# A transformer block on eight cores: the order of the query projections, the latent context and the first values ahead of the attention scores

## The chip, the cores and the metric

The program runs on the 8 NeuronCores of one Trainium2 chip, each with one sequence of the batch and no exchange between them. The metric is the device time of the slowest core in microseconds (us), lower is better. All engine names are those of one core: TensorE (PE, its weight loads PEld), VectorE (DVE), ScalarE (ACT), GpSimd (POOL) and SyncE (SP), which issues the transfers.

## The reference

One decoder block on x (8, 512, 512): causal self-attention with rotary embedding, cross-attention to 64 context rows through a latent of 128, and a feed-forward layer with quantized weights. Cut to what matters here:

```python
x = x + attn(layernorm(x))            # 16 heads of 32, 8 key/value heads
#   q = rope(x @ wq); k = rope(x @ wk); v = x @ wv
#   scores = q k^T / sqrt(32), causal blocks; softmax; out @ wo
x = x + xattn(layernorm(x), ctx, seg) # kv_c = kv @ W_kvc
#   k_nope = kv_c @ W_uk; v = kv_c @ W_uv; k_rope = rope(kv_c @ W_kr)
#   q_c = q @ W_dq; q_nope = q_c @ W_uq; q_rope = rope(q_c @ W_qr)
x = x + ffn(layernorm(x))             # hadamard, 8-bit rows, ternary weights, silu(gate) * up
```

## The kernel before, in words

Each core keeps its 512 rows in on-chip memory from start to end. Every engine runs one list of instructions written out by hand, and semaphores order the lists against each other: an engine that waits lets nothing behind it in its list pass. The eight PSUM banks are named by hand too; `take(bank)` makes TensorE wait until the last reader of that bank is done.

The part around the change runs from the layer norm to the first attention scores. In TensorE's list (L744 to L792) it is: warm-up matmuls, transposes of the normalised rows, key projection (`project_keys`, banks 2 and 3), query projection in two parts j = 1 and 2 (`project(j)`), each of an even and an odd half for the rotary embedding (banks 4, 5 and 6, 7). Each half is 12 matmuls of 512 columns, three products for each of four chunks. Among them stand the small pieces for the cross-attention, which the score stage later uses: `latent_context` (the context projected to the latent, bank 7), `rotary_keys` (bank 1) and `by_heads(wuk_sb, "kT", half, half)` (the latent expanded to keys of eight heads, banks 0 and 1). `values(0)` is the first quarter of the self-attention's values (bank 0). Two warm-up matmuls into bank 6 follow, and then two waits, `stack0a` and `stack1a`, before the loop of 32 `scores_for_max` steps.

VectorE rotates what was projected: for j = 0 (keys), 1, 2 (queries) `rotate(j)` does four multiplies out of PSUM, in the order (0, 2, 1, 3), the first two from the even half and the last two from the odd half; `combine(j)` adds and subtracts them, ScalarE rounds the results (`high_parts(j)`) and VectorE takes the rest (`low_parts(j)`). `context_keys()` stands between `low_parts(1)` and `rotate(2)`. Then VectorE takes the 32 maxima, one for each pair of score banks (banks 2 and 3, 4 and 5, 6 and 7 in turn).

SyncE moves the rounded parts and rests from on-chip memory to on-chip memory, into the layout that the score matmuls read: `stack(j, half)` is six transfers of 128 KB, four of which wait for `high_parts(j)` and two for `low_parts(j)` where j is 1 or 2:

```python
load_wuqT(0)
stack(0, 0, "stack0a")
stack(1, 0, "stack1a")
load_wuqT(1)
stack(1, 1, "stack1b")
load("in_wuv", ...)
stack(0, 1, "stack0b")
stack(2, 0, "stack2a")
stack(2, 1, "stack2b")
```

The score loop waits for stacks 0a and 1a at its start, for 1b at step 8, for 0b and 2a at step 16 and for 2b at step 24. ScalarE's list in this part is `high_parts(0)`, the copy of the latent context, `high_parts(1)`, the two copies of the latent keys, `high_parts(2)`, the copy of the first values (L1048 to L1054).

Of the kernel before, what the change touches and what calls it, by code (L numbers as in the profile page):

```python
# [94 lines left out]
def block_kernel(nc, x, seg, ctxT, wq, wk, wv, wo, wkvc, wdq, wuqT, wqr, wuk, wkr2, wkrs2, wuv, wox,  # L95
                 gateT, upT, downT, had, rope_self, rope_cross, krope, iota, ident, out):
    ctx = ExitStack()
    with ctx:
# [10 lines left out]
        def place(name, shape, dt, offset=None):  # L109
            size = {F32: 4, F32R: 4, I32: 4, BF16: 2, F8: 1}[dt]  # L110
            for n in shape[1:]:
                size *= n
            return nc.alloc_sbuf_tensor_at(name, shape, dt, offset=room(size) if offset is None else offset)
# [86 lines left out]
        wuk_sb = place("wuk_sb", [P, H, P], F32, A_P)  # L200
# [4 lines left out]
        kT = place("kT", [P, H, LK], F32, A_ST + 12288)  # L205
# [173 lines left out]
        def _(pe):  # L379
# [3 lines left out]
            def take(*banks):  # L383

                need = {}
                for b in banks:
                    if b in reader:
                        name, k = reader[b]
                        need[name] = max(need.get(name, k), k)
                for name, k in need.items():  # L390
                    pe.wait_ge(sems[name], k)
# [9 lines left out]
            def warm_up(count, b):  # L401


                take(b)
                for _ in range(count):
                    pe.matmul(ps[:, b, 0:P], ones[:, :], ones[:, :], start=True, stop=True)  # L406

            def project_keys(odd, half):

                pe.wait_ge(sems["xt"], 2 * half + 2)  # L410
                pe.wait_ge(sems["in_wk"], 16)
                q = slice(256 * half, 256 * half + 256)
                for c in range(KC):
                    mm = pe.matmul(ps[:, 2 + odd, q], wk_sb[:, c, odd * P:(odd + 1) * P], xT[:, c, q],  # L414
                                   start=c == 0, stop=c == KC - 1)
                if half:
                    mm.then_inc(sems["proj"], 1)
                    reader[2 + odd] = ("rope_m", 4)

            def project(j, odds=(0, 1)):  # L420

                pe.wait_ge(sems["xq_lo"], 2)
                pe.wait_ge(sems["wq_lo" if j == 1 else "wq_lo2"], 1)
                for odd in odds:
                    b = 2 + 2 * j + odd
                    take(b)
                    cols = slice((2 * j - 2 + odd) * P, (2 * j - 1 + odd) * P)
                    for c in range(KC):
                        mm = three_products(ps[:, b, :], wq_hi[:, c, cols], wq_lo[:, c, cols], xq_hi[:, c, :], xq_lo[:, c, :],
                                            c == 0, c == KC - 1)  # L430
                    mm.then_inc(sems["proj"], 1)
                    reader[b] = ("rope_m", 4 * j + 4)

            def latent_context():

                pe.wait_ge(sems["in_ctx"], 80)
                for c in range(KC):
                    mm = pe.matmul(ps[:, 7, 0:LK], wkvc_sb[:, c, :], ctxT_sb[:, c, :], start=c == 0, stop=c == KC - 1)
                mm.then_inc(sems["kv_ps"], 1)
                reader[7] = ("kv", 1)  # L440

            def rotary_keys():

                pe.wait_ge(sems["kv"], 1)
                for v in range(2):
                    mm = pe.matmul(ps[:, 1, v * LK:(v + 1) * LK], wkr_sb[:, v, :], kvT[:, :], start=True, stop=True)
                mm.then_inc(sems["kr_ps"], 1)
                reader[1] = ("kr", 1)

            def by_heads(w, name, half, b, heads=range(8)):  # L450

                if 0 in heads:
                    pe.wait_ge(sems["in_wuk" if name == "kT" else "in_wuv"], 16)
                    take(b)
                for u in heads:
                    mm = pe.matmul(ps[:, b, u * LK:(u + 1) * LK], w[:, 8 * half + u, :], kvT[:, :], start=True, stop=True)
                if 7 in heads:
                    mm.then_inc(sems[name + "_ps"], 1)
                    reader[b] = (name, half + 1)
# [35 lines left out]
            def values(t, chunks=range(KC)):  # L495
                b = t % 2
                if 0 in chunks:
                    pe.wait_ge(sems["in_wv"], 16)
                    take(b)
                for c in chunks:  # L500
                    mm = pe.matmul(ps[:, b, 0:G * HD], xT[:, c, t * P:(t + 1) * P], wv_sb[:, c, :],  # L501
                                   start=c == 0, stop=c == KC - 1)
                if KC - 1 in chunks:
                    mm.then_inc(sems["v_ps"], 1)
                    reader[b] = ("vw", t + 1)
# [84 lines left out]
            def three_products(to, a, a_lo, b, b_lo, start, stop=False):  # L590

                pe.matmul(to, a, b, start=start, stop=False)  # L592
                pe.matmul(to, a, b_lo, start=False, stop=False)  # L593
                return pe.matmul(to, a_lo, b, start=False, stop=stop)  # L594
# [158 lines left out]
            project_keys(1, 0)  # L753
            for odd in range(2):
                project_keys(odd, 1)
            project(1)
            latent_context()
            project(2, (0,))
            rotary_keys()
            project(2, (1,))  # L760
            for half in range(2):
                by_heads(wuk_sb, "kT", half, half)
            values(0)
            warm_up(2, 6)
            pe.wait_ge(sems["stack0a"], STACKED)
            pe.wait_ge(sems["stack1a"], STACKED)
# [121 lines left out]
        def _(act):  # L888
            def copy_out(name, k, to, b, cols=512):

                act.wait_ge(sems[name + "_ps"], k)
                act.copy(to, ps[0:to.shape[0], b, 0:cols]).then_inc(sems[name], 1)
# [5 lines left out]
            def high_parts(j):  # L898
                for odd in range(2):
                    act.wait_ge(sems["rope_c"], 2 * j + odd + 1)  # L900
                    act.copy(parts_of[j][:, odd, :], rot[:, 2 * odd, :]).then_inc(sems["rope_h"], 1)
# [38 lines left out]
            def values(t):  # L940
                act.wait_ge(sems["v_ps"], t + 1)
                act.copy(vw[:, t, :], ps[:, t % 2, 0:G * HD]).then_inc(sems["vw"], 1)
# [104 lines left out]
                act.copy(wq_hi[:, :, cols], wq_sb[:, :, cols]).then_inc(sems["wq_hi"], 1)  # L1047
            high_parts(0)  # L1048
            copy_out("kv", 1, kvT[:, :], 7, LK)
            high_parts(1)  # L1050
            for half in range(2):
                copy_out("kT", half + 1, kT[:, 8 * half:8 * half + 8, :].rearrange("p h k -> p (h k)"), half)
            high_parts(2)
            values(0)  # L1054
            for n in range(32):
                work, *which = BESIDE[n]
                if work == "keys" and which[2] == 1:
                    half, m = which[0:2]
# [3 lines left out]
                elif work == "vT" and which[1] == 1:  # L1062
                    half = which[0]
# [772 lines left out]
```

## Time and profile before

| what | value |
|---|---|
| median of 3 runs | 311.29 us (309.12 to 311.83) |
| the profiled execution | 309.4 us |
| its span, slowest core (core 0) | 307.5 us; the cores 304.2 to 307.5 |
| TensorE busy, share of the span | 284.4 us, 92% |
| VectorE | 245.5 us, 80% |
| ScalarE | 164.9 us, 54% |
| GpSimd | 128.3 us, 42% |
| mean granted TensorE clock | 0.971 on core 0, 0.982 on the median of its die |

The profiled execution's time is its span and 1.9 us around it. Busy shares are averages over stages with different limits, so they don't tell what a change in one stage is worth. Times in the rows below count from the span's start on that core.

### The profile page before, as it was taken

To read this page: it belongs to the slowest core of one execution; us is meant where nothing else is said; L and a number is where in the kernel's file an instruction comes from. 1 tells how busy PE (TensorE), PEld (TensorE's weight loads), DVE (VectorE), ACT (ScalarE), POOL (GpSimd) and SP (SyncE) were. 2 spreads that over 40 slices of the span, in tenths; PEclk is the share of its full clock that TensorE was granted. 3 is DMA by queue.
4 is the path that set the end of the run, shared out by engine and by line. 5 is a ranking of instruction groups with operands and counts; after the bars stand their busy time and mean duration, and the time that the engine had idled before them with its cause. 6 is when DMAs were issued, how large, how long until landed. Compare 5 with 4: busy or idle time off the path is not lost.

```text
span 307.5 us, 5154 instructions; the slowest of 8 cores (304.2 to 307.5 us)
## 1 busy us (share of the span) xinstructions
PE 284.4 (92%) x2032; PEld 211.4 (69%) x2032; DVE 245.5 (80%) x354; ACT 164.9 (54%) x207; POOL 128.3 (42%) x107
## 2 busy tenths in 40 slices
PE   7899999999799996999999989898999999796986
PEld 6788987865232331344899988687889999694554
DVE  1689789999568999637479997988976779999993
ACT  2542302212889678799575504523848534757661
POOL 1458400010256874336169954142110667595500
PEclk9799999999899997899999999799999999999999
DMA  6998999999990019474001704400000000000102
GB/s 145 300 311 168 205 217 173 177 344 312 342 288 33 9 64 275 155 227 162 2 3 43 230 2 136 136 2 0 0 3 2 3 0 2 2 2 0 35 1 102
DMA packets 14167, 35.49 MB, mean 115 GB/s; under 512 B 1760, under 2 KB 2656, under 8 KB 12864
## 3 DMA queue, kind: packets, MB, share of 16 engines
q1 hardware_dynamic: 13488, 34.05, 40.4%
q0 software_dynamic: 656, 1.11, 1.4%
q8 instruction: 16, 0.26, 0.4%
q14 instruction: 7, 0.06, 0.1%
HBM read 29.07 MB, written 1.05 MB: 98 GB/s over the span
## 4 chain that ended last, share of the span: by engine, by line
PE 58%; DVE 24%; ACT 6%; issue 5%; DMA 4%; POOL 2%; SPq 0%; DVEq 0%; ACTq 0%
PE ps L697 7%; DVE negmax L1257 5%; PE ps L568 5%; PE ps L599 3%; PE ps L529 3%; PE ps L709 3%; PE ps L511 3%; PE ps L592 3%; PE ps L594 3%; PE ps L593 3%; PE ps L542 3%; PE ps L414 2%; DMA wst<-in_downT 2%; PE ps L501 2%; PE ps L584 2%
## 5 line engine op out<-in xcount | busy, mean ns | idle before, releaser
L1257 DVE TENSOR_REDUCE negmax<-ps 128x2 f32<-128x1024 f32 x32 | 38.0, 1221 | 2.5 <-PE ps L511 1.1
L957 ACT ACTIVATE pt<-ps 128x1024 f32<-128x1024 f32 x32 | 31.0, 1023 | 10.1 <-PE ps L529 10.0
L529 PEld LDWEIGHTS ps<-qs,ks 98*128 98x128 f32 x64 | 11.0, 202 | 21.3 <-ACT pt L957 15.8
L529 PE MATMUL ps<-qs,ks 98*128 98x512 f32 x64 | 22.3, 460 | 3.4 <-ACT pt L957 1.8
L511 PE MATMUL ps<-ks,qs 96*128 96x512 f32 x64 | 23.3, 448 | 0.0
L1004 ACT ACTIVATE sgate<-sg 128x512 f32<-128x512 f32 x16 | 10.1, 629 | 19.4 <-DVE sg L1402 19.3
L1700 POOL TENSOR_TENSOR psum<-pt,pt 128x1024 f32<-128x1024 f32 x4 | 10.0, 2496 | 24.3 <-ACT pt L957 13.7
L697 PE MATMUL ps<-fqT,up_w 128*128 128x128 bf16 x256 | 16.9, 219 | 3.0 <-DVE hid L1413 3.0
L1739 POOL TENSOR_TENSOR ex<-ex,xrec 128x1024 f32<-128x1024 f32 x4 | 11.5, 2882 | 18.9 <-DVE xrec L1364 18.9
L709 PE MATMUL ps<-had_sb,hid 128*128 128x128 f32 x128 | 17.8, 282 | 1.1 <-ACT hx L1011 1.1
L1759 POOL TENSOR_TENSOR hy<-hx 128x512 f32<-128x512 f32 x7 | 8.9, 1271 | 23.4 <-DVE hx L1423 23.4
L542 PE MATMUL ps<-pt,vw 128*32 128x512 f32 x128 | 18.4, 648 | 0.0
L697 PE MATMUL ps<-fqT,gate_w 128*128 128x128 bf16 x256 | 16.9, 219 | 0.8 <-ACT fqT L995 0.8
L1640 POOL TENSOR_SCALAR vare<-mv 128x1 f32<-128x1 f32 x12 | 4.0, 331 | 32.7 <-DVE mv L1183 32.7
L1706 POOL DMA_DIRECT2D qs<-rows x4 | 2.4, 595 | 36.4 <-ACT rows L948 36.4
L697 PEld LDWEIGHTS ps<-fqT,up_w 128*128 128x128 fp8e4 x256 | 14.8, 98 | 3.5 <-DVE hid L1413 3.5
L709 PEld LDWEIGHTS ps<-had_sb,hid 128*128 128x128 f32 x128 | 15.6, 192 | 1.5 <-ACT hx L1011 1.3
L697 PEld LDWEIGHTS ps<-fqT,gate_w 128*128 128x128 fp8e4 x256 | 15.2, 98 | 1.9 <-ACT fqT L995 1.0
L1722 POOL TENSOR_TENSOR vp_lo<-vp,vp_hi 128x512 fp32r<-128x512 f32 x8 | 15.1, 1922 | 3.2 <-ACT vp_hi L1110 3.2
L737 PE MATMUL ps<-down_w,f2qT 128*128 128x512 fp8e4 (+1 forms) x80 | 14.5, 336 | 1.7 <-ACT f2qT L1034 1.5
L406 PE MATMUL ps<-ones 128*128 128x128 f32 x70 | 13.2, 335 | 1.0 <-POOL ones L1644 1.0
L568 PE MATMUL ps<-wo_sb,aT 128*128 128x512 f32 x32 | 14.0, 596 | 0.0
(203 smaller groups left out, 812.6 us busy)
## 6 DMA issues: line engine op xcount, KB each, us to landing
wox_sb<-in_wox SPq DMA_DIRECT2D x8, 512.0 KB, 11.4
wst<-in_gateT SPq DMA_DIRECT2D x4, 1024.0 KB, 16.2
wst<-in_upT SPq DMA_DIRECT2D x4, 1024.0 KB, 7.4
wst<-in_downT SPq DMA_DIRECT2D x4, 1024.0 KB, 6.8
qs<-parts SPq DMA_DIRECT2D x24, 128.0 KB, 8.9
wuqT_sb<-in_wuqT SPq DMA_DIRECT2D x2, 768.0 KB, 12.1
ks<-parts SPq DMA_DIRECT2D x12, 128.0 KB, 8.3
xcur<-in_x SPq DMA_DIRECT2D x4, 256.0 KB, 5.7
```

What stands on the lines that cost most here:

```text
L406: pe.matmul(ps[:, b, 0:P], ones[:, :], ones[:, :], start=True, stop=True)
L511: mm = pe.matmul(ps[:, b0 + u, :], qs[0:96, h + u, t * P:(t + 1) * P], ks[0:96, h // 2, :], start=True, stop=True)
L529: mm = pe.matmul(ps[:, b0 + u, :], ks[0:98, pair, kt * P:(kt + 1) * P], qs[0:98, 2 * pair + u, :], start=True, stop=True)
L542: mm = pe.matmul(ps[HD * strip:HD * (strip + 1), b, :], vw[:, kt, g * HD:(g + 1) * HD], pt[(8 * c + 2 * kt + strip // 2) % 8][:, 512 * (st ...
L568: mm = pe.matmul(ps[:, t + 2, :], aT[:, c, t * P:(t + 1) * P], wo_sb[:, c, :], start=c == 0, stop=c == KC - 1)
L697: mm = pe.matmul(ps[:, b, u * P:(u + 1) * P], w[:, c, f:f + P], fqT[:, t % 2, c, :], start=c == 0, stop=c == KC - 1)
L709: mm = pe.matmul(ps[:, b, u * P:(u + 1) * P], hid[t % 2][:, 4 * g + u, :], had_sb[:, 0, 0:P].bitcast(F32), start=True, stop=True)
L737: mm = pe.matmul(ps[:, b, cols], f2qT[:, k, :], down_w[:, k, cols], start=k == 0, stop=k == FC - 1)
L957: act.activation(pt[j % 8][:, :], ps[:, b0:b0 + 2, :].rearrange("p b q -> p (b q)"), ACT.Exp, scale=SELF_SCALE).then_inc(sems["probs"], 1)
L1257: dve.tensor_reduce(negmax[:, t, h:h + 2], ps[:, b0:b0 + 2, :], AX.X, ALU.max, negate=True).then_inc(sems["smax"], 1)
L1722: pool.tensor_tensor(to, whole, hi.bitcast(F32), ALU.subtract).then_inc(sems[name + "_lo"], 1)
L1739: pool.tensor_tensor(e, e, xrec[:, t, :].unsqueeze(2).broadcast_to([P, H, LK]), ALU.mult).then_inc(sems["xprob"], 1)
```

## The change

TensorE's list gets another order, and ScalarE's copies follow it. The first query projection is done in two halves, with the latent context and the first values between them. The rotary keys and the first half of the latent keys then come ahead of the second query projection, which is done in one piece, and the second half of the latent keys behind it. On ScalarE the copy of the first values moves ahead of `high_parts(1)`. The lists of VectorE, GpSimd and SyncE are as they were. No instruction is added or removed.

```diff
-            project(1)
+            project(1, (0,))
             latent_context()
-            project(2, (0,))
+            values(0)
+            project(1, (1,))
             rotary_keys()
-            project(2, (1,))
-            for half in range(2):
-                by_heads(wuk_sb, "kT", half, half)
-            values(0)
+            by_heads(wuk_sb, "kT", 0, 0)
+            project(2)
+            by_heads(wuk_sb, "kT", 1, 1)
             warm_up(2, 6)
             pe.wait_ge(sems["stack0a"], STACKED)
             pe.wait_ge(sems["stack1a"], STACKED)
...
             high_parts(0)
             copy_out("kv", 1, kvT[:, :], 7, LK)
+            values(0)
             high_parts(1)
             for half in range(2):
                 copy_out("kT", half + 1, kT[:, 8 * half:8 * half + 8, :].rearrange("p h k -> p (h k)"), half)
             high_parts(2)
-            values(0)
```

## Rows read from the trace of the kernel before

**Rows 1.** Timeline of TensorE, core 0: start, duration, what, [idle before].
```profile
19.94 0.58 PE L592 MATMUL ps<-xq_hi,wq_hi 128*128 128x512 f32 x1
...
22.90 0.39 PE L592 MATMUL ps<-xq_hi,wq_hi 128*128 128x512 f32 x1
...
25.62 1.00 PE L438 MATMUL ps<-ctxT_sb,wkvc_sb 128*128 128x64 f32 x8
26.43 0.48 PE L592 MATMUL ps<-xq_hi,wq_hi 128*128 128x512 f32 x1
...
29.28 0.55 PE L446 MATMUL ps<-kvT,wkr_sb 128*128 128x64 f32 x4
29.64 0.48 PE L592 MATMUL ps<-xq_hi,wq_hi 128*128 128x512 f32 x1
...
32.49 3.68 PE L456 MATMUL ps<-kvT,wuk_sb 128*128 128x64 f32 x32
36.01 1.95 PE L501 MATMUL ps<-wv_sb,xT 128*128 128x256 f32 x8
37.79 0.61 PE L406 MATMUL ps<-ones 128*128 128x128 f32 x4
38.16 0.70 PE L511 MATMUL ps<-ks,qs 96*128 96x512 f32 x2
```
**Rows 2.** Busy time in a window: length, PE, PEld, DVE, ACT, POOL, clock, DMA, GB/s.
```profile
25.70:29.60 3.90, 3.90 (x25) 3.39 (x23) 3.74 (x7) 1.44 (x3) 3.47 (x6) 1.00 1.04 148
```
**Rows 3.** Timeline of VectorE, core 0.
```profile
24.49 2.62 DVE L1239 TENSOR_TENSOR rot<-ps,rope_sb 128x512 f32<-128x512 f32 x4
...
29.88 0.61 DVE L1197 TENSOR_TENSOR ktmp<-ps,krope_sb 128x64 f32<-128x64 f32 x4
...
31.53 2.49 DVE L1239 TENSOR_TENSOR rot<-ps,rope_sb 128x512 f32<-128x512 f32 x4
...
38.89 6.54 DVE L1257 TENSOR_REDUCE negmax<-ps 128x2 f32<-128x1024 f32 x5 [0.25 <-PE ps L511]
```
**Rows 4.** Timeline of ScalarE, core 0.
```profile
28.00 1.22 ACT L901 CAST parts<-rot 128x512 fp32r<-128x512 f32 x2 [1.14 <-DVE rot L1244]
...
36.21 0.59 ACT L892 COPY kT<-ps 128x512 f32<-128x512 f32 x1 [1.20 <-PE ps L456]
```
**Rows 5.** Timeline of SyncE's issues, core 0: stack 1a.
```profile
29.25 3.77 SPq L306 DMA_DIRECT2D qs<-parts  x6
```
**Rows 6.** Stack 1a by its line, core 0: ns to issue, first and last; landings.
```profile
L306 SPq DMA_DIRECT2D qs<-parts x6: 547/600/609, 29.3 to 32.4; - x6
...
DMA to landing us min/median/max: 3.6/4.5/5.3
```
**Rows 7.** The same of stack 0a, core 0.
```profile
L306 SPq DMA_DIRECT2D ks<-parts x6: 585/605/692, 23.7 to 27.0; - x6
...
DMA to landing us min/median/max: 3.8/4.6/6.2
```
**Rows 8.** The same of stack 1a, core 1.
```profile
L306 SPq DMA_DIRECT2D qs<-parts x6: 547/584/593, 27.7 to 30.8; - x6
...
DMA to landing us min/median/max: 3.5/4.1/4.3
```
**Rows 9.** The same of stack 1a, core 6.
```profile
L306 SPq DMA_DIRECT2D qs<-parts x6: 547/596/601, 28.4 to 31.5; - x6
...
DMA to landing us min/median/max: 3.6/4.5/6.3
```
**Rows 10.** Timeline of TensorE behind the score loop, core 0.
```profile
78.53 0.70 PE L529 MATMUL ps<-qs,ks 98*128 98x512 f32 x2 [1.21 <-DVE negmax L1257]
```
**Rows 11.** Busy time in a window, core 0: columns as in rows 2.
```profile
81.60:85.00 3.40, 3.40 (x12) 0.99 (x13) 1.39 (x1) 3.12 (x3) 2.36 (x1) 0.50 0.98 357
```
**Rows 12.** The same, core 4.
```profile
79.80:86.60 6.80, 6.59 (x18) 2.68 (x18) 2.26 (x2) 5.89 (x7) 2.36 (x1) 0.50 1.00 347
```
**Rows 13.** Timeline of TensorE, core 0: the same eight matmuls at either clock.
```profile
82.45 1.93 PE L542 MATMUL ps<-pt,vw 128*32 128x512 f32 x8
...
86.18 1.07 PE L542 MATMUL ps<-pt,vw 128*32 128x512 f32 x8
```

## The prediction, made before the changed kernel ran

> **What bounds the kernel now.** The change lies between the key projections and the first score matmuls, so I read that stretch and not the averages over the span. First the timeline of TensorE from the first query projection to the first scores [rows 1]: one start follows the other, no row has an idle time, and a window of the stretch shows TensorE busy for all of it [rows 2]. Here the order of TensorE's list sets the time, and moving pieces of it makes none of them shorter. Then the stretch's end: the first score matmuls start at 38.16, straight behind the warm-up matmuls of 37.79. They wait for two stacks of transfers, keys (0a) and first queries (1a). Whether these are late is the question, so next come SyncE's issues [rows 5] and the landings [rows 6]. Stack 1a is issued from 29.25 on, its last transfer at 32.4, and that one lands 5.3 later, at 37.7. So the wait is over 0.4 us before TensorE gets there. On core 6 the same stack lands at 31.5 + 6.3 = 37.8 [rows 9], and on core 1 at 30.8 + 4.3 = 35.1 [rows 8]. The stack is the path's near neighbour: on core 0, what makes it later by more than 0.4 us stops TensorE.
>
> Where stack 1a comes from is read backwards. Its four first transfers start when ScalarE has rounded both rotated halves: casts at 28.00 for 1.22 us, so till 29.22 [rows 4]. Those follow VectorE's four rotary multiplies from 24.49 on, 2.62 us together [rows 3]: the first two read the even half of the query projection, the last two the odd half. Before the change the odd half is done at 25.62, when the next matmuls start [rows 1], just as VectorE reaches 24.49 + 1.31 = 25.80. Nothing is spare in this chain.
>
> **TensorE's list after the change.** Prices are start-to-start in [rows 1]: 12 matmuls of half a projection 2.96 (first), 2.72 (behind another half) or 2.85 (behind a small group); latent context 0.81; rotary keys 0.36; 32 latent-key matmuls 3.52, so 1.76 a half; first values 1.78; warm-up 0.37. In the new order: even half from 19.94 to 22.90, context to 23.71, first values to 25.49, odd half to 28.34, rotary keys to 28.70, first latent keys to 30.46, second projection (2.85 + 2.72) to 36.03, second latent keys to 37.79, warm-up to 38.16. It is the same moment as before: the same matmuls, the same five changes between small and large ones. The move itself costs and saves nothing on TensorE.
>
> **What moves.** The odd half ends at 28.34 in place of 25.62: 2.72 us later, by the context and the values ahead of it and the dearer first matmul. VectorE does the two even multiplies at 24.49 as before and then waits; nothing in its list may pass. Behind that wait stand its two combines, two low parts, the rotary keys and the second rotation. ScalarE's casts for 1a move by the same 2.72, and so does SyncE's issue, to 31.97. On ScalarE the copy of the first values now stands ahead of those casts, but its matmuls end at 25.49, long before the casts can start at about 30.7: nothing. Behind SyncE's wait stand the second half of wuqT, stacks 1b, 0b, 2a, 2b and the value and output weights.
>
> **What that wait costs.** The stack took 8.4 us from its first issue to its last landing on core 0 (29.3 to 37.7) [rows 6], 7.4 on core 1 [rows 8], 9.4 on core 6 [rows 9]. From 31.97 on that is a landing at 39.4, 40.4 or 41.4, and against 38.16 a stop of TensorE of 1.2, **2.3** or 3.2 us. I take core 0's own 8.4, as it is the same core and the same transfers. In the stretch the DMA engines are busy all the time and move 148 GB/s [rows 2]. 128 KB take 0.89 us at that rate, against an issue every 0.6 us [rows 6], so the six transfers are bound by moving, not by issuing.
>
> A page of the Trainium skill would have it otherwise. DMA: Bandwidth & Descriptors (Bandwidth) puts the limit of SBUF to SBUF transfers at 435 GB/s, with no loss for small descriptors. By that, 128 KB would move in an estimated 0.3 us, issuing would bind, and the stack would land about as it is issued. The 148 GB/s of the trace speak against it. What it would give here is the second rival.
>
> **What the stop brings along.** After the score loop TensorE sits idle for 1.21 us [rows 10], and the granted clock then falls to 0.50, its lower level, for 3.4 us on core 0 [rows 11] and for 6.8 us on core 4 [rows 12]. A stop of 2.3 us is longer than the idle time that preceded those falls, so I count one low stretch of 3.4 us. The same eight matmuls take 1.93 in it and 1.07 out of it [rows 13], so it loses 3.4 x (1 - 1.07 / 1.93) = **1.5 us**. The bounds are 0 and twice that. It lies on the path: in the loop's first part the maxima come every 1.31 us (five in 6.54) [rows 3] and wait for TensorE's matmuls; VectorE paces the loop only later and can't win back time lost ahead of it.
>
> **What is hidden.** VectorE's rotary keys (1.65, 29.88 to 31.53 [rows 3]) now follow at about 32.7, and the second rotation's odd multiplies at 36.03 plus 1.3, so till about 37.5. The warm-up matmuls need one of those banks at 37.79: 0.3 us to spare, and the stop behind them covers more. ScalarE's copy of the second latent keys (0.59 [rows 4]) starts at 37.8, the casts of the second queries take 1.2 and the low part 0.65, so VectorE can take its first maximum at about 40.2 and not at 38.89. The scores come at 40.9, so the stop hides it. Without a stop the fourth pair of scores, due at 38.16 + 3 x 1.31 = 42.1, needs the first maximum done: 40.2 + 1.2 = 41.4, still in time. The other stacks move by 2.72 with SyncE, their readers by 2.3 + 1.5: they come no later for their readers than now. Were the low clock missing, they could cost the difference, 0.4.
>
> **The sum.** 2.3 + 1.5 = +3.8 us. The profiled execution took 309.4 (span 307.5 and 1.9 around it), so 313.2 for its like. It is 1.9 under the median of the runs, 311.29. I carry the difference over to the median: **315.1 us**. About 1%, 3.1 us, is what a measurement of this kernel can tell from no change.
>
> **Rivals.**
> - **Stop without a low clock.** The matmuls before and after the stop might hold the clock at 1.00. Against it stand the falls after 1.21 us; for it, that those had two shorter gaps right behind them. +2.3 (1.2 to 3.2): 313.6.
> - **No stop to speak of: not slower.** If stack 1a lands late now because stack 0a stands in front of it, it loses nothing by being issued later into an emptier queue. For it: 0a's last transfer lands at 27.0 + 6.2 = 33.2 [rows 7], after 1a's first at 29.3 + 3.6 = 32.9 [rows 6]. Against it: that 3.6 is as short as 0a's own first, 3.8, so the queue was not backed up at 1a's start. If every transfer landed 3.6 after its issue, the last would be there at 32.4 + 2.7 + 3.6 = 38.7, a stop of 0.6, too short for the clock. It decides from a landing at 38.2 on, and gives +0 to 0.6: 311.6.
> - **Low clock for twice as long**, as on core 4, on the core that is slowest: 2.3 + 3.0 = +5.3: 316.6.
> - **The list in the new order does something else.** A gain would need a wait on TensorE in this stretch to take away, and there is none [rows 1, 2].
>
> **How the numbers follow.** Forecast 0.50, stop alone 0.20, no stop 0.16, double low clock 0.10, a gain 0.04. The range takes in the no-stop case and the long one, widened by the runs' own spread of about 1 us: 310.8 to 317.2. Slower by over 1% means a loss over 3.1: of the forecast (2.7 to 4.7 by the bounds of the landing) 0.43, of the stop alone 0.02, the long one 0.10, so 0.55. The others within 1%: 0.41. Faster: 0.04.
>
> **What would show it.** Right: in the changed kernel's profile an idle time of TensorE of 1.2 to 3.2 us between warm-up and first scores, ended by the landing of the first queries' stack at about 40.4; SyncE's issue of that stack at about 32.0; VectorE waiting about 2.7 us for the odd half; a granted clock of 0.50 for some 3.4 us within the first score matmuls. Wrong: scores that start at about 38.2, or a stack that takes under 6.5 us from first issue to last landing, or an idle time with the clock staying at 1.00.

## The result: a little slower, and the profile after

The changed kernel took 1.0074 times as long as the kernel before (95% interval 1.0054 to 1.0094): +2.3 us of 309 to 311. Its profiled execution took 312.6 us, 3.2 more than the one of before. Its median is 311.73 us over 41 runs, that of before, run beside it, 310.81 over 42, so these are only 0.9 apart. Executions in which the cores of one die showed a lower granted clock than those of the other, and executions over 1.5% above the fastest of their kernel, count in no ratio and no row of the table below: this leaves out 6 of 44 of the changed kernel and 14 of 29 of the kernel before beside e0 to e3, the profiled ones of e0, e1 and e7 (319.2, 317.8 and 315.9 us), and almost all on the chip of e8 to e10, which so have no ratio.

The head of its profile first, then the span and granted clock of some of its cores. The busy times are those of before within 2 us, so no work was added: what was added is time in which TensorE stands still or runs at half its clock.

```profile
span 310.7 us, 5154 instructions; the slowest of 8 cores (306.2 to 310.7 us)
...
PE 284.2 (91%) x2032; PEld 211.6 (68%) x2032; DVE 244.0 (79%) x354; ACT 164.9 (53%) x207; POOL 126.7 (41%) x107
```
```profile
core 0: 309.9 us, clock 0.967
core 1: 306.2 us, clock 0.983
...
core 6: 310.7 us, clock 0.973
```

Now TensorE from the first query projection to the first scores, on the slowest core, 6; columns as in [rows 1].

```profile
21.29 0.59 PE L592 MATMUL ps<-xq_hi,wq_hi 128*128 128x512 f32 x1
...
24.25 1.00 PE L438 MATMUL ps<-ctxT_sb,wkvc_sb 128*128 128x64 f32 x8
25.09 1.95 PE L501 MATMUL ps<-wv_sb,xT 128*128 128x256 f32 x8
26.68 0.58 PE L592 MATMUL ps<-xq_hi,wq_hi 128*128 128x512 f32 x1
...
29.60 0.55 PE L446 MATMUL ps<-kvT,wkr_sb 128*128 128x64 f32 x4
29.99 1.95 PE L456 MATMUL ps<-kvT,wuk_sb 128*128 128x64 f32 x16
31.75 0.48 PE L592 MATMUL ps<-xq_hi,wq_hi 128*128 128x512 f32 x1
...
37.32 1.89 PE L456 MATMUL ps<-kvT,wuk_sb 128*128 128x64 f32 x16
39.05 0.66 PE L406 MATMUL ps<-ones 128*128 128x128 f32 x4
41.55 0.70 PE L511 MATMUL ps<-ks,qs 96*128 96x512 f32 x2 [1.83 <-issue]
```

It starts 1.35 later than on core 0 of before (21.29 against 19.94), ahead of anything that the change touches, so read differences. The odd half is done when the rotary keys start: 29.60 - 21.29 = 8.31 in, where [rows 1] has 25.62 - 19.94 = 5.68: 2.63 later. The warm-up starts 17.76 in (before: 17.85), so the list is as long as it was. But the scores follow 2.50 behind the warm-up's start and not 0.37: **a stop of 2.13**. (The 1.83 in the bracket is counted from the warm-up's modelled end. On the eight cores it lies between 1.57 and 1.85. "Issue" means that the profile names no releaser, so that has to come from the transfers.)

VectorE on the same core, answering to [rows 3]; then SyncE's issues and the landings of stack 1a, answering to [rows 5, 6, 9].

```profile
25.91 1.29 DVE L1239 TENSOR_TENSOR rot<-ps,rope_sb 128x512 f32<-128x512 f32 x2
...
29.80 1.29 DVE L1239 TENSOR_TENSOR rot<-ps,rope_sb 128x512 f32<-128x512 f32 x2 [2.61 <-PE ps L594]
...
42.28 1.23 DVE L1257 TENSOR_REDUCE negmax<-ps 128x2 f32<-128x1024 f32 x1 [0.60 <-PE ps L511]
```
```profile
33.10 3.75 SPq L306 DMA_DIRECT2D qs<-parts  x6
```
```profile
L306 SPq DMA_DIRECT2D qs<-parts x6: 547/598/606, 33.1 to 36.3; - x6
...
DMA to landing us min/median/max: 3.3/4.3/5.2
```

The four multiplies of [rows 3], one block of 2.62 there, are two blocks with a wait of 2.61 for the odd half between them. The stack is issued from 33.10 to 36.3, and its last transfer lands 5.2 later, at 41.5; the scores start at 41.55. Stack 0a is no cause of the stop: its last transfer landed at 33.3. From first issue to last landing it took 8.4 us (8.0 to 8.4 on the eight cores). The first maximum waits for the scores, not for VectorE's own list.

Last, the clock behind the stop: on core 6, and on core 1, which had a stop as well (columns as in [rows 2], the clock third from the end).

```profile
42.10:45.50 3.40, 3.40 (x10) 2.64 (x9) 1.88 (x2) 0.00 (x0) 0.00 (x0) 0.50 1.08 218
```
```profile
36.99 0.66 PE L406 MATMUL ps<-ones 128*128 128x128 f32 x4
39.24 0.70 PE L511 MATMUL ps<-ks,qs 96*128 96x512 f32 x2 [1.59 <-issue]
```
```profile
40.00:43.40 3.40, 3.40 (x17) 2.93 (x16) 3.19 (x3) 0.37 (x1) 0.00 (x0) 1.00 1.10 160
```

In one window of equal length core 6 ran 10 matmuls at 0.50 and core 1 ran 17 at 1.00. From the first scores to the last maximum core 6 took 43.00 us (41.55 to 84.55); core 1 took 41.36 (39.24 to 80.60), which is also what core 0 of before took (38.16 to 79.52). So the low clock cost **1.64**. Core 1 is the only core without it, and its span, 306.2, is by 2.1 the shortest. From the first projection to the last maximum core 6 has 63.26, core 0 of before 59.58: **+3.68**. Behind the last maximum nothing moved: to the span's end it is 225.9 us after and 226.1 before (medians of the eight cores). On the two cores compared it differs: 228.0 on core 0 of before, 226.2 on core 6. So the 3.2 between the two profiled spans are 1.35 of a later start, 3.68 of this stretch and 1.8 less behind it.

### The profile page after: what moved, and what is told of

It is laid out like the page before. It is cut to its first block, busy times and chain, and to the rows that moved or that the text cites. A ratio compares the mean times of both kernels' runs of the same rounds, so it can differ in the third digit from the quotient of the medians.

```text
span 310.7 us, 5154 instructions; the slowest of 8 cores (306.2 to 310.7 us)
## 1 busy us (share of the span) xinstructions
PE 284.2 (91%) x2032; PEld 211.6 (68%) x2032; DVE 244.0 (79%) x354; ACT 164.9 (53%) x207; POOL 126.7 (41%) x107
## 4 chain that ended last, share of the span: by engine, by line
PE 33%; DVE 15%; POOL 3%; ACT 3%; issue 3%; DVEq 0%; ACTq 0%
PE ps L697 7%; PE ps L568 4%; PE ps L599 3%; PE ps L709 3%; PE ps L584 2%; DVE f2s L1452 2%; PE ps L594 1%; PE ps L593 1%; PE ps L592 1%; POOL ex L1739 1%; PE ps L737 1%; PE ps L635 1%; PE ps L634 1%; ACT down_w L933 1%; PE ps L670 1%
## 5 line engine op out<-in xcount | busy, mean ns | idle before, releaser
L511 PE MATMUL ps<-ks,qs 96*128 96x512 f32 x64 | 24.0, 458 | 1.8 <-issue 1.8
L529 PEld LDWEIGHTS ps<-qs,ks 98*128 98x128 f32 x64 | 10.8, 200 | 20.6 <-ACT pt L957 15.3
L1700 POOL TENSOR_TENSOR psum<-pt,pt 128x1024 f32<-128x1024 f32 x4 | 10.0, 2512 | 24.7 <-ACT pt L957 13.7
L697 PEld LDWEIGHTS ps<-fqT,up_w 128*128 128x128 fp8e4 x256 | 14.8, 98 | 3.5 <-DVE hid L1413 3.5
L511 PEld LDWEIGHTS ps<-ks,qs 96*128 96x128 f32 x64 | 10.4, 194 | 6.2 <-DVE negmax L1257 3.5
## 6 DMA issues: line engine op xcount, KB each, us to landing
wuqT_sb<-in_wuqT SPq DMA_DIRECT2D x2, 768.0 KB, 10.8
```

What stands on the lines that cost most here:

```text
L511: mm = pe.matmul(ps[:, b0 + u, :], qs[0:96, h + u, t * P:(t + 1) * P], ks[0:96, h // 2, :], start=True, stop=True)
L529: mm = pe.matmul(ps[:, b0 + u, :], ks[0:98, pair, kt * P:(kt + 1) * P], qs[0:98, 2 * pair + u, :], start=True, stop=True)
L697: mm = pe.matmul(ps[:, b, u * P:(u + 1) * P], w[:, c, f:f + P], fqT[:, t % 2, c, :], start=c == 0, stop=c == KC - 1)
```

## The experiments

Theory 1: the odd half of the first projection, done later, makes stack 1a late, TensorE stops at the loop's start, and the clock falls behind the stop. Rival: the stop comes with the rotary keys and latent keys ahead of the second projection; and a second question, since one core's 3.7 became 2.3 in the time: what sets the slowest core. Theory 3, below, answers that it is a core whose stacks land late.

All of them in one table. "Core" is the median of the spans of all cores over the comparable executions, "slowest" the median of the slowest of the eight; the kernel before was run again beside each group and stands ahead of it. The changed kernel's row is from all its comparable runs.

| kernel | core | slowest | ratio to before (95%) |
|---|---|---|---|
| before | 304.9 | 307.0 | |
| changed kernel | 308.4 | 309.7 | 1.0074 (1.0054 to 1.0094) |
| e0 | 305.2 | 305.9 | 1.0017 (0.9961 to 1.0072) |
| e1 | 305.4 | 307.9 | 1.0023 (0.9983 to 1.0063) |
| e2 | 307.8 | 308.8 | 1.0059 (1.0030 to 1.0087) |
| e3 | 306.9 | 311.6 | 1.0172 (1.0112 to 1.0232) |
| before, second group | 304.7 | 307.1 | |
| e4 | 305.0 | 307.5 | 1.0008 (0.9960 to 1.0056) |
| e5 | 303.5 | 307.4 | 1.0006 (0.9953 to 1.0059) |
| e6 | 307.0 | 310.8 | 1.0123 (1.0083 to 1.0163) |
| e7 | 308.1 | 310.3 | 1.0086 (1.0045 to 1.0127) |
| before, third group | 304.5 | 306.6 | |
| e11 | 303.9 | 305.8 | 0.9973 (0.9915 to 1.0032) |

**e0, the kernel before, unchanged.** 

> The kernel before, unchanged, to see how its cores and runs spread. Theory 1 (the changed kernel pays for a late stack of first queries: a stop of TensorE of about 2 us, then a low clock worth about 1.6): ratio 1.000, no stop over 0.4 us ahead of the first scores on most cores. But where before stops on some core at times, as its 0.2 to 0.5 us to spare on cores 0, 4 and 6 would allow, some cores show a stop and a clock of 0.50 behind it; then the spans of the cores fall into groups some 2 to 3 us apart. Theory 2 (before never pays this, the change's loss is 3.8 us in the profile and 2.3 us in the runs because something later gives time back): spans of the cores in one group.

Measured: 1.0017, so two copies of one kernel agree within an interval of about half a per cent. Its profiled execution shows that the kernel before stops too, on some cores at times. Core 3, the slowest with 317.4, TensorE:

```profile
35.95 0.61 PE L406 MATMUL ps<-ones 128*128 128x128 f32 x4
42.51 1.19 PE L511 MATMUL ps<-ks,qs 96*128 96x512 f32 x2 [5.95 <-issue]
```

Its stack 1a was issued from 27.6 on, no later than on the other cores, and took 14.8 to land. Two cores without a stop over 0.5 at the loop's start or in it have spans of 304.3 and 304.9; two with a stop of 0.94 or 1.57 and the clock still at 1.00 have 305.0 and 305.4; the four with a stop of 2.17 to 5.95 and a low clock behind it have 308.5 to 317.4.

**e1, the changed kernel with the first projection whole.**

```diff
-            project(1, (0,))
+            project(1)
             latent_context()
             values(0)
-            project(1, (1,))
             rotary_keys()
```

> The changed kernel with the first query projection in one piece again, context and first values behind it; rotary keys and half the latent keys stay ahead of the second projection. Theory 1 (late odd half, late stack): the stack is issued about 9.3 us after the first projection's start as in before, no stop, ratio 1.000 (0.997 to 1.003). Theory 2 (the second half of the change costs: VectorE's second rotation or the keys' copies come too late for the first scores): still about 1.005 to 1.008.

Measured: core 305.4, ratio 1.0023. What is left of the change (rotary keys and half the latent keys ahead of the second projection, the values ahead of the second projection too) costs nothing that these runs can tell.

**e2, the kernel before with the halves alone.**

```diff
-            project(1)
+            project(1, (0,))
             latent_context()
+            values(0)
+            project(1, (1,))
             project(2, (0,))
...
-            values(0)
             warm_up(2, 6)
```

(ScalarE's copy of the values goes ahead of `high_parts(1)`, as in the change.) 

> The kernel before with the first half of the change alone: first query projection in two halves, context and first values between; the rest in the order of before. Theory 1: the same stop of about 1.6 to 2.1 us as the changed kernel and the low clock behind it, ratio 1.007 (1.005 to 1.010). Theory 2: about 1.000 to 1.003.

Measured: core 307.8, ratio 1.0059, within what Theory 1 said. Its stop on core 6, TensorE's timeline:

```profile
37.76 0.66 PE L406 MATMUL ps<-ones 128*128 128x128 f32 x4
40.37 0.85 PE L511 MATMUL ps<-ks,qs 96*128 96x512 f32 x2 [1.94 <-issue]
```

Every core has such a stop (1.5 to 1.9), and five of the eight the low clock behind it. Of the 3.5 by which the core median grew in the changed kernel the halves alone bring 2.9, and without them 0.5 is left: the rival is out as the main cause.

**e4, a smaller dose: only the latent context between the halves.**

```diff
-            project(1)
+            project(1, (0,))
             latent_context()
+            project(1, (1,))
             project(2, (0,))
```

> The kernel before with the latent context alone between the halves of the first projection: the odd half 0.9 us later in place of 2.7. Theory 1 (the stack of first queries is late by what the odd half is late, less what it had to spare): a stop of 0 to 0.7 us on most cores, too short for the low clock; median of the core spans 0.3 to 0.6 us over before, where the changed kernel had 3.4. If any split of the projection costs the same: over 2 us.

Measured: core +0.3, ratio 1.0008. Core 0, TensorE:

```profile
36.34 0.61 PE L406 MATMUL ps<-ones 128*128 128x128 f32 x4
37.12 0.70 PE L511 MATMUL ps<-ks,qs 96*128 96x512 f32 x2 [0.18 <-issue]
```

From warm-up to scores it is 0.78 in place of 0.37: a stop of 0.4 for a stack that is about 0.9 later. So the stack had some 0.5 to spare, as [rows 1, 6] have it (0.4), and a stop this short brought no low clock there. Core 1 is the exception: its stack took 10.2, it stops for 2.0, and the clock stays at 1.00. At step 16 six of the eight cores stop for 0.4 to 2.2 (in the kernel before, one): stack 2a lands at 59.2 to 61.6, before at 55.0 to 60.2, while the loop starts only some 0.4 later.

**e3, the changed kernel with warm-up matmuls through the stop**: `warm_up(2, 6)` becomes `warm_up(12, 6)`. It takes away the idle time but not the wait. 

> The changed kernel with 12 in place of 2 warm-up matmuls ahead of the first scores, some 1.85 us more of them, about as long as the stop. They compute nothing that is used. If the low clock is a term of its own: scores start as in the changed kernel, the clock stays at 1.00 in the first score matmuls, and the kernel is 1.6 us faster than the changed one, ratio to before about 1.002. If the stop alone is what is lost (the rival without a low clock): the time of the changed kernel, 1.007.

Measured: half missed. The core median is 306.9, 1.5 below the changed kernel, about as much as the low clock had cost; but the slowest core is later, and the ratio is 1.0172 where 1.002 was expected. Core 4 shows both: TensorE at the loop's start and at its step 16, and the clock behind each.

```profile
37.65 2.90 PE L406 MATMUL ps<-ones 128*128 128x128 f32 x24
40.30 0.70 PE L511 MATMUL ps<-ks,qs 96*128 96x512 f32 x2
...
64.34 0.93 PE L511 MATMUL ps<-ks,qs 96*128 96x512 f32 x2 [2.30 <-issue]
```
```profile
40.30:43.70 3.40, 3.40 (x18) 2.93 (x17) 2.45 (x2) 0.37 (x1) 0.00 (x0) 1.00 1.05 245
64.60:68.00 3.40, 3.40 (x9) 2.67 (x9) 1.36 (x2) 0.00 (x0) 0.00 (x0) 0.51 1.04 285
```

The scores start with no idle time and at full clock. But 24 us later, where the loop waits for stack 2a, TensorE stops for 2.30, and the low clock comes there. The stop was moved, not removed, on the cores whose later stacks are late: core 4 of this execution has 309.8 and core 0, without a stop at either place, 306.1. Core 2, the slowest with 315.1, has a stop at both: its stack 1a was issued from 30.7 on and its last transfer landed 10.8 later.

**e6, the changed kernel with useful work in the stop**: the second quarter of the values comes ahead of the loop, and the loop's first two places for work beside the scores (the table BESIDE) are left empty. The copy out of the bank moves with it, and the bank is 0 in place of 1.

```diff
+            values(1)
             warm_up(2, 6)
...
-BESIDE = [("values", 1, 0), ("values", 1, 1), ...
+BESIDE = [("none",), ("none",), ...
```

> The changed kernel with values(1), 1.8 us of matmuls from the first two steps of the score loop, ahead of the loop, where it stopped for 1.8 to 2.1 us. Theory 1: no low clock in the first score matmuls, the stop filled with work that is needed anyway; median of the core spans 2.5 to 3.4 us under the changed kernel, so within 1 us of before. Theory 3 adds that 2a, still 2.7 us later, is then late for step 16 as in the run with more warm-up matmuls, so the slowest core gains less: 0 to 2 us against the changed kernel, ratio to before 1.000 to 1.008.

Measured: missed. The core median is 1.45 below the changed kernel, and the slowest core above it. TensorE on core 0, the clock at both places, and two cores' spans:

```profile
36.52 1.95 PE L501 MATMUL ps<-wv_sb,xT 128*128 128x256 f32 x8
38.30 0.61 PE L406 MATMUL ps<-ones 128*128 128x128 f32 x4
39.02 1.62 PE L511 MATMUL ps<-ks,qs 96*128 96x512 f32 x6
...
61.51 0.70 PE L511 MATMUL ps<-ks,qs 96*128 96x512 f32 x2 [2.50 <-issue]
```
```profile
39.00:42.40 3.40, 3.38 (x15) 2.89 (x16) 2.80 (x4) 0.00 (x0) 0.00 (x0) 1.00 1.06 234
62.50:65.90 3.40, 3.40 (x10) 2.67 (x9) 2.20 (x2) 0.00 (x0) 0.00 (x0) 0.50 1.04 221
```
```profile
core 0: 309.0 us, clock 0.972
...
core 3: 303.1 us, clock 0.994
```

The first stop is filled, and step 16 comes earlier against stack 2a, which is still issued behind the late 1a. Seven of the eight cores stop there, for 0.9 to 3.0, and five of these drop the clock. Core 3 stops for 0.94 and keeps it: 303.1.

**e7, e3 with 16 more warm-up matmuls ahead of step 16** (`warm_up(8, 0)` in front of the wait for 0b and 2a): work that computes nothing, 1.8 us long on core 0. 

> The changed kernel with 12 warm-up matmuls ahead of the loop and eight more (some 1.5 us) ahead of the wait at step 16. Theory 3: a typical core gets slower, by about 1 to 1.5 us against the run without the eight, but TensorE stays at the full clock while stack 2a is late, so the slowest core gets faster by 1 to 3 us. Otherwise (late stacks don't set the slowest core): the slowest core slower by the same 1 to 1.5 us as the typical one.

Measured: against e3 the core median rises by 1.2 and the slowest core falls by 1.3; ratio 1.0086 in place of 1.0172, each against its own before, with intervals that overlap a little. So this points to, and doesn't prove, a typical core that pays for work it had no stop for (four of e3's eight have none at step 16), and a slowest core that gains by it. Its trace doesn't bear out the second half: on core 4, the slowest there with 314.0, the stack is later still, and TensorE stops for 3.02 behind the added matmuls, with a low clock after it.

**e5, the kernel before with the load of the value weights (`wuv`) moved behind stack 2a**, and their users in the loop moved back. 

> The kernel before with the load of the value weights (wuv, 1 MB) behind stack 2a in SyncE's list and the matmuls that read them at steps 17 to 20 in place of 12 to 15 (values(3) at 13 and 14). Theory 3 (in the kernel before the slowest of eight cores is one on which a stack is late for its step, mostly 2a at step 16, and the changed kernel, being later itself, has fewer such cores, so that of 3.4 us of a core's loss only 2.3 show in the slowest): 2a lands some 2.5 us earlier against its step, the slowest core comes down by 1 to 3 us against before, the median of the core spans by 0 to 1; ratio 0.991 to 0.998. Theory 2 (late stacks don't set the slowest core): ratio 0.998 to 1.003.

Measured: 2a now lands at 53.7 to 56.1 (55.0 to 60.2 before), and no core waits for it. The core median falls by 1.2, but mostly not by this: from first scores to last maximum the six cores without any stop take 40.3 to 40.6, and in the kernel before the seven without one at step 16 took 41.4. So 0.7 to 1.0 of it comes with the reordered work in the loop. The slowest doesn't fall, and the ratio, 1.0006, missed what was expected. Core 5, the slowest of the profiled execution, shows what took the place:

```profile
60.68 1.10 PE L456 MATMUL ps<-kvT,wuv_sb 128*128 128x64 f32 x8 [1.54 <-DMA wuv_sb<-in_wuv]
```

The moved load is now late on that core, and on core 6 by 0.49; the other six have no such wait.

**e8, e9, e10: the stacks earlier still.** e8 is e5 with the two loads of wuqT behind stacks 1a and 1b; e9 is e8 with `values(1)` ahead of the loop; e10 is e6 with e5's move of the load. 

> The kernel before with the value weights behind stack 2a (as in the earlier run) and the two halves of wuqT behind stacks 1a and 1b: nothing but key and query stacks in front of the first scores from 24 us on. If the slowest core of before is one whose first stacks wait behind the weight loads: stack 0a and 1a land 1 us or more earlier on the late cores, slowest core 1 to 3 us under before, median of the core spans 303.5 to 304.5, ratio 0.990 to 0.997. If these late cores come from the on-chip transfers themselves: as the run with the value weights alone, ratio about 1.000.

> The last one and values(1) ahead of the score loop, which gives stack 1a 1.8 us more before it is waited for, at 0.4 us of TensorE's time. Theory 3 (late stacks set the slowest core): the slowest core comes nearer to the median of the cores than in any other run, within 2 us; ratio to before 0.990 to 0.996, faster than both kernels. If lateness doesn't set it: 0.4 us slower than the run without it.

> The run with values(1) in the stop (the changed order kept), and in addition the value weights' load behind stack 2a with their matmuls at steps 17 to 20. Theory 1 and 3 together (the change costs by the late stack 1a at the loop's start and by the late stack 2a at step 16, and by nothing else): no stop of over 0.5 us at either place on most cores, median of the core spans within 1 us of before (304 to 306), 2 to 3 us under the run with values(1) alone, slowest core 2 us or more under it; ratio to before 0.997 to 1.005. If something else in the changed order costs: the core median stays at 307 or over.

Inconclusive as to time: no ratio. What the traces show is e5's new wait again, on some cores in e8, on six of eight in e9 and on all eight in e10 (0.4 to 2.6). In e10 no core stops over 0.5 at the loop's start, and only one at step 16 (0.93), as its expectation had it. Its core 0, TensorE:

```profile
62.68 1.18 PE L456 MATMUL ps<-kvT,wuv_sb 128*128 128x64 f32 x8 [1.98 <-DMA wuv_sb<-in_wuv]
```

A low clock follows it, 13.7 us at 0.50 on this core.

**e11, e5 with `values(1)` ahead of the loop and the users of `wuv` one place further back than there**: no halves, and more of TensorE's work ahead of the first wait than the stacks need. 

> The kernel before with the value weights behind stack 2a and their matmuls at steps 18 to 21, and values(1) ahead of the score loop: stack 1a gets about 1.8 us and stack 2a some 3 us more before TensorE waits for them, at 0.4 us of TensorE's time, less what moves beside VectorE's maxima. Theory 3 (the slowest of eight cores is set by late stacks): no core with a stop over 0.5 us ahead of the loop or at step 16 in most executions, median of the core spans 303.5 to 305, the slowest core within 2 us of it; ratio to before 0.990 to 0.996 and under the changed kernel's by 1 to 1.7%. If late stacks don't set it: ratio 0.998 to 1.003.

Measured: core 303.9, slowest 305.8, both 0.6 to 0.8 below the kernel before, ratio 0.9973 with an interval from 0.9915 to 1.0032: not to be told from before and a miss of the 0.990 to 0.996 expected, and no version here was shown to beat the kernel before. Core 3, TensorE:

```profile
36.40 3.67 PE L501 MATMUL ps<-wv_sb,xT 128*128 128x256 f32 x16
39.90 0.61 PE L406 MATMUL ps<-ones 128*128 128x128 f32 x4
40.27 1.61 PE L511 MATMUL ps<-ks,qs 96*128 96x512 f32 x6
```

No idle time, and stack 1a is there at 37.5, 2.7 before the scores. No core of this execution stops for over 0.3 at the loop's start or at step 16. Yet over the runs the slowest core still stands 1.9 above the core median (2.1 in the kernel before), so late stacks are not all that sets it.

## Why the prediction was right and where it was wrong

**TensorE's list ends at the same moment.** Right: 17.76 from the first projection to the warm-up, 17.85 before.

**The odd half is 2.72 later, and VectorE, ScalarE and SyncE with it.** Right: 2.63; VectorE's wait 2.61 (said about 2.7). SyncE's issue is at 32.4 on core 0 and 33.1 on core 6; counted from the first projection that is 11.8 on both, and 12.0 was said (31.97 - 19.94).

**The stack takes 8.4, the stop is 2.3.** Right, by the value chosen and not only by its bounds: 8.0 to 8.4 on all cores, stop 2.13. (The prediction's own 31.97 + 8.4 - 38.16 gives 2.2.) That 8.4 was the one to take is in part luck, as e0's core 3 with 14.8 shows. e2 and e4 show the cause: 2.7 later gives the stop, 0.9 later a stop of 0.4. The rival of no stop, an emptier queue that makes up for a later issue, is refuted: the stack was issued about as 0a's last transfer landed (33.1 and 33.3 on core 6), and over the eight cores it was hardly quicker for it (median 8.2, before 8.4; on core 6 alone 8.4 for 9.4). The Trainium skill, DMA: Bandwidth & Descriptors (Bandwidth), has 435 GB/s as the limit for transfers within on-chip memory; the estimate from it, 0.3 us for 128 KB, would have the stack land about as it was issued. Six such transfers took 8.4 us, and the measurement decides.

**The low clock costs 1.5.** Right in kind and size on seven of eight cores: 0.50 for 3.4 us, 1.64 lost on core 6. Core 1 had the stop (1.59) without it. That it is a term of its own, beside the stop, e3 shows: warm-up matmuls in the stop keep the clock at 1.00 and give 1.5 back on the core median.

**What is hidden stays hidden.** Right: the first maximum waits for TensorE, and e1 shows that the moved small pieces cost nothing measurable.

**The other stacks come no later for their readers; without the low clock they could cost 0.4.** The first half held: no core of the changed kernel stops at step 16. The second was too small. Where e3 and e6 took the low clock or the stop away, stack 2a cost 0.6 to 3.0 on the cores that stopped for it, and the low clock besides on the seven that stopped longest (1.96 to 3.02). Stop and low clock had been covering a later wait.

**The sum, +3.8, carried over to the median.** This step missed: "I carry the difference over to the median". For a core the sum is right: +3.68 on core 6 against core 0, +3.5 in the core median. The time is that of the slowest of eight cores, and it rose by 2.3 by the ratio (2.7 by the table's slowest core). In the kernel before the slowest core stands 2.1 above the core median, in the changed one 1.3. So the typical cores took the whole loss, and the core that sets the time a smaller one.

Why it lost less is not settled. The likely reason is that in the kernel before the slowest core is often one whose stacks land late anyway, with a stop and a low clock of its own, so that a later stack 1a adds less to it. e0's trace shows such cores in the kernel before (308.5 to 317.4), and e3 and e6 fit: where the first stop is filled, the typical core gains and the slowest loses, by stack 2a. e7 speaks both ways. Against it as the whole reason stand e11 and the two first profiles. Core 0, the slowest of before, has no stop at the loop's start or at step 16. In the changed kernel the spans of the seven cores with the low clock rise with the time at which their first projection starts, from 308.3 (core 3, 19.37) to 310.7 (core 6, 21.29), and only the last to start, core 2 (22.30, 310.3), breaks the order. So a core can also be the slowest by a late start ahead of the change, and no run here separates the two. Open as well is why one stack takes 7.4 us on one core and 14.8 on another, in executions that are otherwise alike; I saw no pattern by core.

**The verdict.** 2.3 is within what I called no change, which had 0.41; slower by over 1% had 0.55. The difference is the one that the rival of a stop alone had, and the median, 311.73, lies in the range near the value of the rival without a stop, 311.6. Neither of the two happened: stop and low clock were both there. So it is a right mechanism with a sum for the wrong core, and that its time lies in the range is luck, since the range was widened for rivals that were wrong.

## What to carry to other kernels

A move that leaves one engine's list as long as it was can still cost: follow the chain that hangs on the moved piece (here odd half, rotation, rounding, issue, landing) to the first reader, and compare its landing with the reader's time. A stop on TensorE is priced with the clock behind it, and filling it pays only if the next wait down the list has room, for it arrives earlier by what was won. With eight cores and the slowest counted, read a change on the slowest core and on a typical one: here they differ, +2.7 and +3.5, and a sum worked out on one core is not that of the time.

## What the runs showed of the hardware

- Behind stops of the same length the clock fell on some cores and not on others: seven of eight in the changed kernel (1.57 to 1.85 shown idle; core 1 with 1.59 kept 1.00), five of eight in e2 (1.5 to 1.9). It stayed at 1.00 behind 0.94 and 1.67 on cores 3 and 7 of e6, and behind 2.00 on core 1 of e4.
- The same six transfers of 128 KB took from 7.4 us (before, core 1) to 14.8 (e0, core 3) from first issue to last landing.
